# Queries of both cross attentions projected token-major and turned by identity products, two heads at once; the input check's products placed between the fills

## The diff under test

The query of a cross attention is projected with the token on the partition (the bias by a product of ones and a diagonal), split by ScalarE and VectorE straight into slots of `nat`, 64 columns to a head, and turned by identity products of 128 columns, two heads at once, into `qc`; ScalarE copies it out of PSUM. A head is the upper or lower half of a pair, and the keys of the other half are zero, so a step multiplies the pair. GpSimd writes the parts of the maxima into the same slots, and the pair is turned and copied again, with its maxima, ahead of the steps. The keys are stored right behind the split, and land in eight transfers instead of four. The steps begin after fewer fills (`lead`). The check's Gram products stand between the fills of the first cross attention, its sums and verdict among the steps; the sums for the scales stand among the steps of the first attention, and their absolute values are taken by ScalarE instead of GpSimd. Warming products are fewer in some places and more at the start.

```diff
-WARM = dict(a0=18, c0=8, a1=48, c1=28)
+WARM = dict(a0=25, a1=48, c1=8)
+STACK_BANK = (1, 2, 3, 0)
+GRAMS = (11, 4)
...
-    c.lead = 6 if kind == "causal" else 7
+    c.lead = 6 if kind == "causal" else 3.5
     c.turn_lag = 0.6
 
     c.pool_splits = kind == "cross"
-    c.turn_at = 2.2 if c.pool_splits else 1.2
-    c.warm = 7
+    c.turn_at = 2.4 if c.pool_splits else 1.2
+    c.turns = 8 if kind == "cross" else c.units
     c.early, c.batches = (6, 20) if kind == "causal" else (0, 0)
     return c
...
+def turn_key(c, i):
+
+    u, half = divmod(i, c.turns // c.units)
+    return c.unit_fills * (u + 1) + c.turn_at + half
...
+    if c.kind == "cross":
+        late = step_key(c, c.steps - 1)
+        at = [(step_key(c, t) + 0.1, ("exp", t)) for t in range(c.steps)]
+        at += [(min(step_key(c, t), late + 0.001 * t) + 0.15, ("evacuate", g)) for g, t in last.items()]
+        at += [(turn_key(c, i) + 0.05, ("maxima", i)) for i in range(c.turns)]
...
+        def key_runs(eng, k, done):
+
+            v = parts_k[k].rearrange("s (d i e) t -> e (s d) i t", d=HD, e=2)
+            for e in range(2):
+                o = ks_c[64 * e:64 * e + STACK, :].rearrange("p (i e t) -> p e i t", e=2, t=SC)[:, e]
+                for place, part, count in K_RUNS:
+                    eng.dma_start(o[HD * place:HD * (place + count)], v[e, HD * part:HD * (part + count)]).then_inc(done, 16)
...
             def project_query(k, r=0):
-                w = (w_c0 if k == "c0" else w_c1)[:, 0:D]
-                J, _ = split_q[k]
-                nc.tensor.matmul(bank(0)[:, 0:S], w, xT[:, :], start=True, stop=True).then_inc(J["mm"], 1)
+
+                w, b = (w_c0 if k == "c0" else w_c1)[:, 0:D], bias_diag[:, 0 if k == "c0" else 1, :]
+                for j in range(TILES):
+                    o = bank(0)[:, j * P:(j + 1) * P]
+                    nc.tensor.matmul(o, xT[:, j * P:(j + 1) * P], w.rearrange("p (d h) -> p h d", d=HD), start=True, stop=False)
+                    last = nc.tensor.matmul(o, ones[:, :], b.rearrange("p (d h) -> p h d", d=HD), start=False, stop=True)
+                last.then_inc(query[k]["mm"], 1)
+
+            def stacks_pe(k, r=0):
+
+                J = query[k]
+                pe.wait_ge(J["rep"], r + 1)
+                pe.wait_ge(J["l"], r + 1)
+                for b, at in enumerate(STACK_BANK):
+                    for i in range(2):
+                        for j in range(TILES):
+                            h = j * 16 + 4 * b + 2 * i
+                            last = nc.tensor.matmul(bank(at)[:, i * S + j * P:i * S + (j + 1) * P],
+                                                    nat[:, 0, h:h + 2, :].rearrange("p c s -> p (c s)"), identb[:, :],
+                                                    start=True, stop=True)
+                    last.then_inc(J["tp"], 1)
...
+                    base = 64 * (h % 2) if n < P else 0
+                    return nc.tensor.matmul(o, pair_of(h)[base:base + n, qt * P:(qt + 1) * P],
+                                            k_stack[k][base:base + n, h * SC:(h + 1) * SC], start=True, stop=True)
...
+                        if c.kind == "cross" and i % 8 == 0:
+                            pe.wait_ge(query[k]["ev"], i // 8 + 1)
+                        score_fill(k, i, P if r == 0 else STACK).then_inc(A["s_mm"], 1)
+                        if k == "c0":
+                            grams_pe(GRAMS[0] + GRAMS[1] * i, GRAMS[1])
+                        if k == "c1" and i < c.unit_fills + c.lead:
 
                             keep_warm(6, 2 if i >= c.unit_fills else 1)
...
+                        if c.kind == "cross":
+                            for j in range(TILES):
+                                h = j * 16 + 2 * i
+                                last = nc.tensor.matmul(bank(7)[:, S + j * P:S + (j + 1) * P],
+                                                        nat[:, 0, h:h + 2, :].rearrange("p c s -> p (c s)"), identb[:, :],
+                                                        start=True, stop=True, skip_group_check=True)
+                            last.then_inc(A["m_tp"], 1)
+                            continue
...
-                        if c.has_max and i == 0:
-                            keep_warm(6, c.warm)
-                        if c.has_max and i % c.unit_steps == 0:
+                        if c.kind == "cross" and i == 0:
+                            pe.wait_ge(query[k]["ev"], 4)
+                        if c.kind == "cross" and i % 2 == 0:
+                            pe.wait_ge(A["m_ev"], m0 + i // 2 + 1)
+                        if k == "a0" and i % c.unit_steps == 0:
                             pe.wait_ge(row[i // c.unit_steps], 16 * (r + 1 + c.before["maxed"]))
                         if i >= 2:
                             pe.wait_ge(A["exp"], t0 + i - 1)
                         scores(k, i).then_inc(A["sc"], 1)
                         if c.kind == "hyper" and i % 2:
                             keep_warm(4, 1)
+                        if k == "a0" and r == 0 and i in (9, 11, 13):
+                            alphas_pe((i - 9) // 2, f0 + c.fills)
+                        if k == "c0" and i == 13:
+                            flag_sums_pe()
+                        if k == "c0" and i == c.steps - 1:
+                            pe.wait_ge(flag_of["safe"], 1)
+                            loaded["pe"] = pe.value_load(safe[0:1, 0:1], min_val=0, max_val=1)
...
+            def alphas_pe(chunk, maxima):
+
+                if chunk == 0:
+                    pe.wait_ge(prep["abs"], 2)
+                    pe.wait_ge(ini["ones"], 1)
+                    pe.wait_ge(att["a0"]["s_max"], maxima)
+                    nc.tensor.matmul(bank(4), ones[:, :], bin_t[:, 1, 0:FH1], start=True, stop=True)
+                    return
+                for t in (2 * chunk - 2, 2 * chunk - 1):
+                    last = nc.tensor.matmul(bank(5)[:, 0:D], ones[:, :], bin_t[:, 1, FH1 + t * D:FH1 + (t + 1) * D],
+                                            start=(t == 0), stop=(t == FH1 // P - 1), skip_group_check=True)
+                if chunk == 2:
+                    last.then_inc(prep["alpha"], 1)
...
+            def grams_pe(first, count):
...
+                own = len(sources)
+                sources += [chk[:, i * P:(i + 1) * P] for i in range(NX // P)]
+                sources += [chk[0:DC, NX + i * P:NX + (i + 1) * P] for i in range((B - 1) * SC // P)]
+                last = len(sources)
+                for i in range(first, min(first + count, last + 1)):
+                    if i == 0:
+                        nc.tensor.matmul(bank(6)[:, P:2 * P], upper(w_c0[:, 0:D]), upper(w_c0[:, 0:D]), start=True, stop=True,
+                                         skip_group_check=True)
+                        continue
+                    if i - 1 == own:
+                        pe.wait_ge(ld["check"], 16 * 2)
+                    x = upper(sources[i - 1])
+                    ins = nc.tensor.matmul(bank(6)[:, 0:P], x, x, start=(i == 1), stop=(i == last), skip_group_check=True)
+                    if i == last:
+                        ins.then_inc(flag_of["gram"], 1)
...
             project_query("c0")
-            flag_pe()
-            alphas_pe()
-            flag_sums_pe()
-            keep_warm(6, WARM["c0"])
+            grams_pe(0, GRAMS[0])
+            stacks_pe("c0")
             pe.wait_ge(prep["alpha_ev"], 2)
-            pe.wait_ge(flag_of["safe"], 1)
-            flag = pe.value_load(safe[0:1, 0:1], min_val=0, max_val=1)
             attention_pe("c0")
...
             keep_warm(6, WARM["c1"])
+            pe.wait_ge(ini["fresh"], 2)
+            stacks_pe("c1")
             attention_pe("c1")
...
+                J, o = query[k], slots(0, "q", 3, 2)
+                act.wait_ge(J["mm"], r + 1)
+                nc.scalar.activation(slots(0, "q", 0), by_chunk(bank(0), "q"), ACT.Copy).then_inc(J["h"], 1)
+                act.wait_ge(J["h"], r + 1)
+                nc.scalar.activation(o, slots(0, "q", 0).unsqueeze(2).broadcast_to([P, QH, 2, HD]), ACT.Copy).then_inc(J["rep"], 1)
+                for b, at in enumerate(STACK_BANK):
+                    act.wait_ge(J["tp"], 4 * r + b + 1)
+                    nc.scalar.activation(qc[:, b * 512:(b + 1) * 512], bank(at), ACT.Copy).then_inc(J["ev"], 1)
...
+                        act.wait_ge(A["m_tp"], u0 * c.turns // c.units + i + 1)
+                        nc.scalar.activation(qc[:, i * S:(i + 1) * S], bank(7)[:, S:2 * S], ACT.Copy).then_inc(A["m_ev"], 1)
...
+                        if k == "a0" and r == 0 and i in (2, 3):
+                            n = (i - 2) * FH1
+                            act.wait_ge(ld["weights"], 16 * 3)
+                            nc.scalar.activation(bin_t[:, 1, n:n + FH1], f1w[:, n:n + FH1], ACT.Abs).then_inc(prep["abs"], 1)
+                        if k == "a0" and r == 0 and i == c.steps - 1:
```

(119 more changed lines are left out.)

95 lines of the change are left out of this document (26 added, 69 removed).

## The program it belongs to

```python
x = x + L0_attn(layernorm(x))            # a0: causal, 32 score heads, differential
x = x + L0_xattn(layernorm(x), ctx)      # c0: cross, 16 heads of 8, 512 keys
x = x + L0_ffn(layernorm(x))             # f1: GELU, weights w -> alpha * sign(w)
x = x + L1_attn(layernorm(x))            # a1: hyperbolic, 16 heads
x = x + L1_xattn(layernorm(x), ctx)      # c1: cross, 16 heads, then an MLP
x = x + L1_ffn(layernorm(x))             # f2: SwiGLU

# cross attention (c0)
q = (x @ Wq + bq); k = (ctx @ Wk + bk); v = (ctx @ Wv + bv)   # per head [S, 8], [512, 8]
attn = softmax(clip(q @ k.T * 8**-0.5, -CLAMP, CLAMP))
attn = where(any(isnan(attn)), 1 / 512, attn)
out = (attn @ v) @ Wo + bo
```

## The kernel as it stood

| | |
|---|---|
| time, median of 3 runs | 259.47 us (258.94 to 260.59) |
| the profiled execution: its own time | 258.35 us |
| its span on the slowest core (core 1) | 256.5 us |
| busy TensorE matmul / VectorE / ScalarE / GpSimd | 203.8 / 117.9 / 117.8 / 75.5 us |
| chain that ended last, by engine | PE 51%, VectorE 18%, DMA 13%, ScalarE 9% |
| on it: store of the query parts and their way back | 3.3% and 3.8% of the span |

### Profiler output for the unedited kernel

One profiled execution on the slowest core, in us unless ns is written; L12 is line 12 of the kernel. 1 busy time (PEld: TensorE's weight loads), 2 busy tenths in 40 slices (PEclk: granted clock), 3 DMA queues, 4 the chain that ended last, 5 costly groups with the idle time before them and its releaser, 6 DMA issues.

```text
span 256.5 us, 3961 instructions; the slowest of 8 cores (251.0 to 256.5 us)
## 1 busy us (share of the span) xinstructions
PE 203.8 (79%) x1528; PEld 110.7 (43%) x1528; DVE 117.9 (46%) x327; ACT 117.8 (46%) x166; POOL 75.5 (29%) x156
## 2 busy tenths in 40 slices
PE   7689998795871998995599699498508799999675
PEld 3486575563550244442265364244203324444344
DVE  0458867733460978701226370001482097860122
ACT  8457764583212017782462390077523001768352
POOL 6068888992337111100190026030000011110000
PEclk9869999998896799999689779869965999999999
DMA  6611000079643000050000015273000300000000
GB/s 143 206 15 8 6 2 6 2 207 230 96 66 61 0 1 4 1 184 11 5 4 0 0 31 119 37 143 42 3 0 30 62 0 1 4 1 4 0 0 20
DMA packets 9001, 11.24 MB, mean 44 GB/s; under 512 B 3664, under 2 KB 6864, under 8 KB 8688
## 3 DMA queue, kind: packets, MB, share of 16 engines
q1 hardware_dynamic: 8352, 8.17, 13.7%
q0 software_dynamic: 480, 2.36, 5.3%
q10 hardware_dynamic: 144, 0.39, 0.5%
HBM read 9.05 MB, written 1.77 MB: 42 GB/s over the span
## 4 chain that ended last, share of the span: by engine, by line
PE 51%; DVE 18%; DMA 13%; ACT 9%; issue 5%; SPq 2%; DVEq 0%; ACTq 0%
PE ps L549 10%; PE ps L408 7%; PE ps L485 6%; PE ps L511 5%; DMA qc<-parts_q_c 4%; DVE mx L1135 4%; DMA parts_q_c<-parts_qk 3%; ACT probs L919 3%; DMA w_ctx_sb<-w_ctx 3%; DMA qs<-parts_k_a 2%; PE ps L626 2%; PE ps L661 2%; PE ps L519 2%; SPq L1576 2%; PE ps L499 2%
## 5 line engine op out<-in xcount | busy, mean ns | idle before, releaser
L919 ACT ACTIVATE probs<-ps 128x1024 f32<-128x1024 f32 (+1 forms) x48 | 45.5, 954 | 54.6 <-PE ps L511 44.6
L408 PE MATMUL ps<-mask_qk,identb 128*128 128x512 bf16 x215 | 59.1, 407 | 0.1
L1135 DVE TENSOR_REDUCE mx<-ps 128x1 f32<-128x512 f32 x64 | 40.8, 685 | 20.5 <-PE ps L485 20.4
L408 PEld LDWEIGHTS ps<-mask_qk,identb 128*128 128x128 bf16 x215 | 22.4, 105 | 25.2 <-issue 6.8
L485 PE MATMUL ps<-ks_c,qc 128*128 128x512 bf16 x64 | 24.4, 402 | 9.7 <-DMA qc<-parts_q_c 8.1
L1151 DVE RECIPROCAL rden<-ps 128x8 f32<-128x8 f32 x20 | 4.1, 207 | 51.7 <-PE ps L626 51.6
L353 POOL CAST m_parts<-mx 128x8 bf16<-128x8 f32 x8 | 1.5, 190 | 76.8 <-DVE mx L1135 49.8
L511 PE MATMUL ps<-qc,ks_c 128*128 128x256 bf16 x128 | 19.4, 274 | 0.2
L549 PE MATMUL ps<-probs,v_c 128*32 128x256 f32 x256 | 19.2, 389 | 0.0
L485 PEld LDWEIGHTS ps<-ks_c,qc 128*128 128x128 bf16 x64 | 6.1, 97 | 26.4 <-DVE mx L1135 14.9
L511 PEld LDWEIGHTS ps<-qc,ks_c 128*128 128x128 bf16 x128 | 11.3, 98 | 8.7 <-issue 3.7
(11 more groups left out here) (251 smaller groups left out, 350.5 us busy)
## 6 DMA issues: line engine op xcount, KB each, us to landing
chk<-ctx_all SPq DMA_DIRECT2D x1, 1344.0 KB, 13.9
chk<-x_all SPq DMA_DIRECT2D x1, 1024.0 KB, 8.6
ks_c<-parts_k_c POOLq DMA_DIRECT2D x4, 256.0 KB, 5.4
parts_k_c<-parts_ck POOLq DMA_DIRECT2D x2, 384.0 KB, 4.9
f2w<-w_f SPq DMA_DIRECT2D x1, 576.0 KB, 5.6
f1w<-w_f SPq DMA_DIRECT2D x1, 512.0 KB, 7.6
ks_c<-parts_k_c POOLq DMA_DIRECT2D x4, 128.0 KB, 8.0
wa<-w_a ACTq DMA_DIRECT2D x1, 384.0 KB, 5.9
```

Of the source, the lines that this page charges most:

```text
L408: nc.tensor.matmul(bank(b), identb[:, :], mask_qk[:, :, :].rearrange("p a b -> p (a b)"), start=True, stop=True)
L919: nc.scalar.activation(o[:, :, 0:n], slot[:, :, 0:n], ACT.Exp, scale=SCALE, bias=eps_col[:, 2:3] if c.kind == "hyper" else 0.0).then_inc(A ...
L1135: return nc.vector.tensor_reduce(mx[:, f:f + 1], src, AX.X, ALU.max, negate=True)
```

## A guess before measuring

Cross attentions were taken as bound first by a transfer, then by the pace of the maxima; -10 - 6 - 4 - 1.7 + 3 = -18.7 us, 16.5 kept, giving 243.0 us, 238.0 to 249.0 in 8 of 10 cases.

## Timing with the edit

The kernel now needs 4.6% less time.

The kernel takes 248.01 us (median; 245.95 to 248.51) against 260.03 us (258.94 to 260.68) beside it: a ratio of 0.9535, 95% interval 0.9475 to 0.9596. That is 12.0 us less, inside the range and 4.5 us short of the forecast. The profiled execution took 245.95 us; its span on the slowest core, now core 3, is 244.1 us.

What follows compares the result with a forecast made beforehand.

Steps and rivals of the forecast that it cites:

- the query's transfers: From projection to first fill of both cross attentions: store and way back leave the path, 10 us less in the first, 6 in the second.
- the sum's term for the earlier start of the steps: Both cross attentions: steps start after 12 fills instead of 16, 2 us less in each, 4 in all.
- The sums for the scales: Moved into the first attention, where TensorE and ScalarE have little slack: 1.5 us more, an estimate.
- the warming products gone: First attention: the seven warming products ahead of the first step go, 1.68 us less on the chain.
- 2.2 us of the sum had been kept back: Whole kernel: the terms summed to 18.7 us less, of which the forecast kept 16.5.
- The feared outcome: First cross attention: late keys hold first fill at 82 us or later, with stalling sums and low clock; about 263 us, slower 0.03.
- The verdict among the steps and the added warming at the start: The check's verdict falls into the steps and more warming stands at the start: 1.5 us more.

## Review

### Why the prediction was right, and where it failed

The forecast was 16.5 us less, and 12.0 were measured. The main cause of the gain is the one that was named: the queries of both cross attentions no longer go to DRAM and back before the first scores. The stretch from the projection to the first fill (a product that gives scores for their maxima) fell from 14.47 to 5.20 us in the first and from 10.82 to 5.48 us in the second, 9.3 and 5.3 where 10 and 6 were forecast, 14.6 in all on the slowest cores. With transfers of the old size put back into the changed kernel, and nothing else, one run took 261.7 us, 13.7 more, and a little over the kernel before. In the first cross attention the forecast gave all of the gain to the query's transfers. The store took 6.28 us there because the keys were on their way when it started (on all eight cores it landed 0.2 to 0.3 us behind them); put back with the keys out of its way, it took 2.08. That the change also sends the keys ahead, 20 us earlier, is a part of the gain that no term held.

The step that failed is the sum's term for the earlier start of the steps (the products that give the scores again, for exp), 2 us less in each cross attention. It was worked out from the distance of the first fill to the first step, and that did fall, from 12.56 to 7.6 us; but what came after it became as much longer (first fill to the transposed output: 41.15 us before, 41.20 after). With the steps put back to their old place the kernel was 2.5 us faster, by intervals that overlap; with the second error, told below, out of the way as well, 3.0 us faster (241.32 for 244.34), clear of both. So the term was a cost of 3 us and not a gain of 4. Of it 1.6 us are shown in the second cross attention: two turns of the queries with their maxima now stand between the same two steps and share one place in PSUM, and TensorE waits 1.8 us there, each time until ScalarE has copied the first turn out, where it waited 0.2. In the first it is 0.7 us by the median of the cores, not taken apart further. The rest is a lower clock in the final stretch (0.72 for 6 us on five of eight cores, 1.00 on all with the late start), of open cause. The prediction charged the fills that move and the turns that are added, and left out that a turn can start only when the one before it has been copied.

The other error is a cost that no term held. The sums for the scales were priced at 1.5 us where they went, in the first attention; that attention ended 1.56 us earlier all the same, with the warming products gone. What they cost came from an engine off the path: with the sums done earlier, GpSimd's work on the weights starts earlier, and its two operations of 2.34 us then ran beside the norm of VectorE ahead of the first cross attention, which took 4.52 us instead of 0.61. With that work put behind the check's verdict the kernel took 244.34 us, 3.7 less. Put in between, it took 248.33: the norm took 0.60 us again, but the operations of the verdict waited instead, and TensorE for them. The Trainium skill, "SBUF — State Buffer", section "SBUF: two separate sides", says that VectorE and GpSimd share a pair of ports under a lock that one holds for its whole instruction, while the other is fully blocked, and that DMA cannot take part in it. The traces agree: VectorE's operations ended with GpSimd's, and the check's loads at 260 GB/s left the norm at 0.60 us.

The range held because it was wide and 2.2 us of the sum had been kept back, not because these two were foreseen: the time lay 1 us inside its upper end.

The feared outcome, keys that land behind the check's loads and hold the first fill, did not come: the keys, in eight parts, had landed by 59.7 us, the check's loads by 64.1, and the first fill was at 75.65 (71.76 with the scales out of the way). The verdict among the steps and the added warming at the start were put at 1.5 us; this was not measured by itself.

### What to carry to other kernels

When a change lets an engine off the path start earlier, list what it will then run beside: GpSimd's long operations belong where VectorE has on the path no operation with two inputs from SBUF, and no scaling or conversion of a wide tile within SBUF, for these were held here. Work that is moved ahead in an engine's program pays only for what then waits less; read the whole stretch up to the next stage's start, not the distance to its first instruction, and keep a step of other work between two uses of one PSUM place. Before a long transfer is priced by its length, see what other transfers were under way.

### What the hardware showed that was not expected

A VectorE operation that waits for GpSimd is recorded as busy: 0.16 to 0.22 us became 1.25 to 2.01 for one column. The size of its own work does not matter, only what is left of GpSimd's instruction: they ended within 0.02 us of it. An operation with one input on one column was not held (0.15 us beside GpSimd's 2.34); scaling 128 columns with one tile as input was (the norm, 4.52 for 0.61), and converting 512 columns (1.18 for 0.43). Not held were the norm's statistics over 128 columns (0.49 us for two, beside GpSimd's 1.27) and a subtraction with one of its two inputs in PSUM (0.42 beside 2.35).

The loss that the verdict's wait brought had a second part: after 2.6 us of waiting TensorE was granted 0.50 of its clock, 1.2 GHz, for 5.9 us, and the 32 products that took 1.91 us otherwise took 3.62.

A store of 192 KB took 2.07 us where no transfer stood before it, and 3.5 to 6.8 us behind four transfers of keys, landing on each core 0.2 to 0.3 us after these.
